# A graph attention layer: projected tiles are copied two slots later, and scaled and low values are formed over both factors at once

### What does this kernel compute?

```python
h = einsum('bnd,hde->bhne', x, W)
e_src = einsum('bhne,hte->bhtn', h, a_src); e_dst = einsum('bhne,hte->bhtn', h, a_dst)
weight = sum over types t: (adj == t + 1) * (e_src[:, :, t, :, None] + e_dst[:, :, t, None, :])
weight = where(adj == 0, -1e9, leaky_relu(weight, 0.01))
dst = einsum('bhij,bhje->bhie', softmax(weight, -1), h) + bias
out = relu(dst) + h
out = (out - mean) / sqrt(var + 1e-6) * gamma + beta      # per head
return layernorm(x + out as (b, n, 256))
```

### What was edited?

Each copy of a projected tile (`copy_h`) moves on ScalarE from 4 to 5 slots behind its projection for the second batch, and from 5 to 7 slots for the later ones; the square sums over the copies move from 6 and 7 to 7 and 9. The first `make_logits` of a batch moves from slot 12 to slot 13. On VectorE, `scaled_values` and `low_values` each run one operation over both factors (8 x 2 x 65 = 1040 elements a partition) in place of two of 520; the semaphore `v32_made` so counts once a build.

```diff
 def exponentials(r):
-    act.wait_ge(v32_made, (b - 1) * 16)
+    act.wait_ge(v32_made, (b - 1) * 8)
...
 def high_values(i, b, h, half):
-    act.wait_ge(v32_made, 2 * i + 2)
+    act.wait_ge(v32_made, i + 1)
...
-for t in turned_at(n, 4, 5):
+for t in turned_at(n, 5, 7):
     copy_h(t)
-for t in turned_at(n, 6, 7):
+for t in turned_at(n, 7, 9):
     if t % 4 == 3:
         square_h(t // 4)
...
 def scaled_values(i, b, h, half):
-    for f in range(2):
-        e = er[:, b % 2, f, half, h, :]
-        dve.tensor_tensor(v32[:, :, f, :], hb[:], over_e(e, E1), ALU.mult).then_inc(v32_made, 1)
+    e = er[:, b % 2, 0:2, half, h, :].rearrange("p f t -> p t f").unsqueeze(3).to_broadcast([P, IT, 2, E1])
+    hb2 = hb[:].unsqueeze(2).to_broadcast([P, IT, 2, E1])
+    dve.tensor_tensor(v32[:], hb2, e, ALU.mult).then_inc(v32_made, 1)
...
 def low_values(i, b, h, half):
-    dve.wait_ge(v32_made, 2 * i + 2)
+    dve.wait_ge(v32_made, i + 1)
     v = vh[:, h, half * IT:(half + 1) * IT, :, :, :]
-    for f in range(2):
-        ins = dve.tensor_tensor(v[:, :, f, 1, :], v32[:, :, f, :], v[:, :, f, 0, :], ALU.subtract)
-    ins.then_inc(v_made, 1)
+    dve.tensor_tensor(v[:, :, :, 1, :], v32[:], v[:, :, :, 0, :], ALU.subtract).then_inc(v_made, 1)
...
-if b + 1 < B and m in (12, 22):
+if b + 1 < B and m in (13, 22):
     make_logits((b + 1) * 2 + (m == 22))
```

### What does the profiler show before the change?

How to read it: one execution, slowest core, us unless ns; L and a number is a source line. 1 busy time by engine, 2 the same in 40 slices (tenths; PEclk the granted TensorE clock), 3 DMA queues, 4 the chain that set the end, 5 groups by cost and what they waited for, 6 DMA issues and landing times.

```text
span 1372.6 us, 72409 instructions
## 1 busy us (share of the span) xinstructions
PE 1205.2 (88%) x33312; PEld 1166.2 (85%) x33312; DVE 1263.3 (92%) x2267; ACT 1245.6 (91%) x1393; POOL 392.3 (29%) x325
## 2 busy tenths in 40 slices
PE   6699989989899898989999888998989899997970
PEld 4599988988899888989989888988989899897970
DVE  3788899999999899999999999999999999999965
ACT  2999999999999898999999998999999989999930
POOL 1002133142323323232332422332242233233322
PEclk9799999999999999999999999999999999999995
DMA  9733476574856647485655758557475855547341
GB/s 155 118 57 80 65 125 112 88 99 99 126 111 107 129 71 103 120 125 104 102 112 95 102 112 126 105 86 140 69 110 116 131 96 88 80 81 134 75 70 62
DMA packets 112260, 140.28 MB, mean 102 GB/s; under 512 B 5264, under 2 KB 102672, under 8 KB 111952
## 3 DMA queue, kind: packets, MB, share of 16 engines
q0 software_dynamic: 66032, 66.07, 43.0%
q1 hardware_dynamic: 44960, 67.84, 14.9%
q10 hardware_dynamic: 960, 1.70, 0.4%
HBM read 219.09 MB, written 17.17 MB: 172 GB/s over the span
## 4 chain that ended last, share of the span: by engine, by line
PE 77%; ACT 10%; issue 9%; DVE 1%; DMA 1%; POOL 0%; SPq 0%; DVEq 0%; ACTq 0%; POOLq 0%
PE acc L771 70%; ACT s L433 8%; PE hp L753 7%; ACT scrap_h L405 1%; DMA sbc<-scratch_rows 1%; ACT vh L442 1%; DMA wT<-in_wT 0%; DMA scratch_rows<-srow 0%; ACT hs L399 0%; DVE att L672 0%; PE hp L803 0%; POOL r_head L353 0%; DVE bn_row L643 0%; ACT sq L447 0%; PE acc L758 0%
## 5 line engine op out<-in xcount | busy, mean ns | idle before, releaser
L771 PEld LDWEIGHTS acc<-vh,gn 128*128 128x128 fp8e4 x32768 | 1079.5, 98 | 142.6 <-issue 124.9
L771 PE MATMUL acc<-vh,gn 128*128 128x65 f16 x32768 | 1091.7, 194 | 116.0 <-issue 97.9
L433 ACT ACTIVATE s<-sbc,nb 128x1024 int8<-128x1024 f32 x1024 | 1088.1, 1159 | 11.6 <-DMA sbc<-scratch_rows 6.9
L523 DVE TENSOR_TENSOR gn<-s,m 128x2048 uint16<-128x2048 uint16 x256 | 312.2, 1220 | 26.3 <-PE acc L771 16.1
L344 POOL TENSOR_SCALAR m_head<-s_head 128x8 f32<-128x8 f32 x64 | 12.8, 199 | 815.1 <-DVE s_head L589 815.1
L528 DVE TENSOR_SCALAR gn<-gn 128x2048 uint16<-128x2048 uint16 x256 | 181.7, 710 | 2.4
L353 POOL TENSOR_TENSOR r_head<-s_head,exponent 128x8 f32<-128x8 f32 x64 | 139.8, 2184 | 5.3
L753 PE MATMUL hp<-wa,xT 128*128 128x264 f32 x448 | 127.9, 408 | 6.1 <-issue 4.7
L665 DVE TENSOR_TENSOR vh<-v,vh 128x520 f16<-128x520 f32 x128 | 83.5, 694 | 16.6 <-ACT vh L442 16.6
L350 POOL TENSOR_SCALAR s_head<-s_head 128x8 f32<-128x8 f32 x64 | 87.6, 1368 | 27.2 <-DVE s_head L598 27.2
L658 DVE TENSOR_TENSOR v<-hb,er 128x520 f32<-128x520 f32 x128 | 83.9, 697 | 8.5
(11 more groups left out here) (60 smaller groups left out, 649.6 us busy)
## 6 DMA issues: line engine op xcount, KB each, us to landing
m<-in_adjT POOLq DMA_DIRECT2D x64, 512.0 KB, 13.2
sbc<-scratch_rows SPq DMA_DIRECT2D x64, 512.0 KB, 5.2
out<-att SPq DMA_DIRECT2D x16, 1024.0 KB, 5.4
att<-in_x POOLq DMA_DIRECT2D x15, 1024.0 KB, 10.2
att<-scratch_beta POOLq DMA_DIRECT2D x15, 1024.0 KB, 9.9
xT<-in_xT SPq DMA_DIRECT2D x56, 256.0 KB, 5.1
gn<-in_xT ACTq DMA_DIRECT2D x3, 512.0 KB, 4.8
m<-in_x SPq DMA_DIRECT2D x1, 1024.0 KB, 7.9
```

The source lines that it names most:

```text
L433: ins = act.activation(s8[:, n % S_SLOTS, j, :], sbc[:, k % SBC_SLOTS, :], ACT.Identity, bias=odd, scale=SIGN_SCALE)
L523: dve.tensor_tensor(u16(gn[:, n % GN_SLOTS, 0, :, :]), u16(s8[:, n % S_SLOTS, :, :]), u16(mask_of(n)), ALU.bitwise_and).then_inc(and_made, 1)
L771: ins = pe.matmul(out[:, f * E1:(f + 1) * E1], mask, vh[:, h, j, f, part, :], start=(j == 0 and it % 3 == 0 and f == 0 and part == 0), sto ...
```

### What were the times without the change?

| what | value |
|---|---|
| time, median of 3 runs | 1380.96 us (1372.05 to 1390.73) |
| the profiled execution's own time | 1374.35 us |
| its span | 1372.6 us |
| TensorE matmuls, busy | 1205.2 us (88%) |
| VectorE, busy | 1263.3 us (92%) |
| ScalarE, busy | 1245.6 us (91%) |
| GpSimd, busy | 392.3 us (29%) |
| chain that ended last | TensorE 77%, ScalarE 10%, issue 9%, VectorE 1% |

### Did it help?

New time over old: 1.0084, so slower.

The changed kernel takes 1392.3 us (median of 8 runs, 1386.3 to 1400.17) where the kernel before, run beside it, takes 1383.29 us: ratio 1.0084, 95% interval 1.0047 to 1.0121. It is slower, by 9 us by these medians and by about 12 us by the ratio on record. The profiled execution took 1394.5 us, its span is 1392.7 us, 20.1 us above that of the kernel before; this pair lies further apart than the medians do.

The account below looks back on a forecast made before the run. The prediction took VectorE as the pace, with ScalarE right behind: 1381 us less 13 for the merged operations and 3 for the later copies gives 1365 us, range 1346 to 1382.

Parts of the forecast that it names:

- VectorE is the pace, because it has the least idle time: Mid-run, VectorE is busy 196.6 and 191.8 of 200 us, ScalarE right behind; TensorE has the most idle time of the three.
- The merge saves 8 to 20 us, likeliest 13: On VectorE, one operation of 1040 elements for two of 520 saves 0.06 to 0.16 us a pair, over 128 pairs.
- The later copies free ScalarE of its wait, worth 3 us: ScalarE's 38.5 us wait for projections goes; its own work sets a floor close by, so only 3 us are gained.
- TensorE's wait for a projection buffer grows, mostly into idle time that it has: At TensorE's weight loads, the 1.5 us wait for a free projection buffer grows, mostly into idle time it has anyway.
- The strongest way to the other side: If ScalarE seldom leads by nearly four slots, 112 later tiles each stall TensorE up to 0.3 us; no separate chance given.

### Why was the prediction wrong?

**The main cause.** The later copies made the kernel slower, in the batches from the third on. With the copies at their new slots and the old operations the kernel took 1398.9 us against 1375.99 for the kernel before (ratio 1.0168, 1.0139 to 1.0197). With the new operations and the old slots it took 1373.7 us (0.9981), and with only the later batches' copies put back 1376.81 us against 1372.9 (1.0023). The time was lost on TensorE: between 600 and 1200 us, where the chain of waits is TensorE's alone in both kernels, it fell 13.0 us further behind the kernel before. It stood 52.0 instead of 44.1 us in gaps that end when a late packet of its instructions has landed, and its mean granted clock there fell from 0.99 to 0.98.

The forecast was 1365 of 1381 us, a ratio of 0.988; measured was 1.0084, some 28 us more. By the ratios about 10 us of that are the merge (13 us of gain forecast, 3 us measured, not clear of zero) and 17 us are the copies (3 us of gain forecast, 14 us of loss measured in the merged kernel).

**"VectorE is the pace, because it has the least idle time": wrong, and the step that failed.** TensorE's idle time, 116 us in the kernel before, was read as slack. It wasn't: 97.9 us of it stood under "issue", that is, it waited for no other engine, and it sits inside runs of matmuls that have no wait. Work plus its own gaps fills TensorE's time. VectorE was only nearly as full. With 87 us of VectorE's work left out the changed kernel still took 1374.47 us, where the kernel before took 1375.99 beside it.

**"The merge saves 8 to 20 us, likeliest 13": the size was near, the effect wasn't there.** One operation of 1040 elements took 1.24 us (predicted 1.23), and VectorE's busy time fell by 8.9 us, the low end: neighbours overlap, as the prediction had said. But the time of the merge alone is that of the kernel before (0.9981, interval 0.9953 to 1.0009). VectorE waited 6.7 us longer for TensorE. With the copies late the merge may be worth more: the changed kernel's ratio is 1.0084, that of the copies alone 1.0168. The runs don't say why.

**"The later copies free ScalarE of its wait, worth 3 us": the wait went, the worth had the wrong sign.** 38.5 us of waiting became 6.3, and ScalarE's waits for centred rows, for buffers of signs and for logits grew by 49.7 us together. The prediction also put a good part of the 38.5 us into the first 50 us, where no copy moves; there the trace has 6.1 us of it, and 32.4 us later.

**"TensorE's wait for a projection buffer grows, mostly into idle time that it has": it grew little, and the idle time was no cushion.** It is 8.6 us, one wait of 6.0 and small ones. That one wait alone costs nothing that lasts: the kernel with only the later batches' copies put back has it (6.1 us), is 7.7 us behind the kernel before at slot 4 and level with it by slot 64, and takes 1.0023 of the time. The changed kernel doesn't make it good: it is still 5.7 us behind at slot 96.

**The strongest way to the other side, "each later tile stalls TensorE, near 1400 us": right in direction and size, not in the way.** The copies alone give 1398.9 us, but TensorE doesn't stand at projections, so the number was near by luck. With the projections moved along, so that TensorE waits 1.5 us for copies, the ratio is still 1.0128.

**What stays open** is how later copies lengthen TensorE's gaps. In the changed kernel ScalarE ran 4.4 slots ahead of TensorE instead of 3.8 (mean over slots 96 to 223, read from the traces), and the loads of the broadcast rows, which it releases, went out 0.2 slot earlier. Holding those loads back gave 1.0039 (1.0002 to 1.0075) and 1.0076 (1.0039 to 1.0113), neither clear of the changed kernel's 1.0084. The kernel whose projections moved too is slow with a lead of 3.9. The kernel with VectorE lightened has a lead of 4.4 and the loads as early, and is as fast as the kernel before; yet in its profile TensorE took 651.0 us for slots 96 to 223, where it took 641.7 in the kernel before and 657.4 in the changed one, and the rest of the saving lies outside these slots. A changed order of the transfers is therefore a guess that no run confirms, and which transfers it would be isn't known.

### What carries over to other kernels?

An engine whose idle time is put down to "issue" may be the pace: see whether its gaps fall where the program has no wait, and add them to its work before calling another engine the bottleneck. Taking away a wait of an engine that isn't the pace can make a kernel slower (1.0168 here, by a way that isn't shown), so time such a move alone, apart from an operation that saves work. In this kernel of three nearly full engines, freed time on one showed up as its wait for another: 60.4 of 87 us taken off VectorE became waits for TensorE, in the table of waits.

### What did the runs show of the hardware?

- TensorE's instructions came in packets of about 254 (66,624 over 262), and some landed late: 73 gaps of 107.4 us in the kernel before, 85 of 114.7 us in the changed one. Each ended 1.2 to 1.7 us after such a packet landed. By an estimate from the 127.7 matmuls a packet between gaps, the transfer of a packet began a median of 1.2 us (before) and 1.3 us (changed) after TensorE had started on the packet before it. The 128 matmuls of a slot take 4.24 us, so a late transfer had little time to spare. The Trainium skill ("Runtime: NRT & Kernel Launch", section "Instruction fetch mechanics") says that the sequencer fetches blocks of 16 KiB, 256 instructions, over its own DMA queue, and that the cost of crossing a block is mostly hidden. The trace agrees on the blocks (4.29 MB in 262 packets); here the cost was hidden for about seven packets in ten, and the gaps of the rest were 8% of the span.
- The gaps go with traffic on GpSimd's queue: in the changed kernel 0.30 MB in the 3 us ahead of a packet with a gap, 0.06 MB ahead of the others. Whether this traffic is what delays the packets was not tested.
- A long wait of TensorE cost more than itself. In the kernel with only the second batch's copies put back, TensorE waited 9.09 us for a copy, until 196.97 us, and the granted clock stood at 1.2 GHz from 191.1 to 201.3 us: four projection matmuls behind the wait took 2.10 us and the next 128 matmuls 5.28 us, which elsewhere take 1.14 and 4.24 us.
- Two operations of 520 elements on VectorE cost 8.9/128 = 0.07 us a pair more than one of 1040 in busy time, half of the 0.15 us that their durations tell.
